# A fused long-convolution and expert layer on eight cores: another order for the loads, the weight quads and the convolutions of the first stretch

**Profile.** One profiled execution on the slowest core, in us unless ns is written; L12 is line 12 of the kernel. 1 busy time (PEld: TensorE's weight loads), 2 busy tenths in 40 slices (PEclk: granted clock), 3 DMA queues, 4 the chain that ended last, 5 costly groups with the idle time before them and its releaser, 6 DMA issues.

```text
span 2569.8 us, 28108 instructions; the slowest of 8 cores (2557.1 to 2569.8 us)
## 1 busy us (share of the span) xinstructions
PE 2261.2 (88%) x9928; PEld 1644.9 (64%) x9928; DVE 740.3 (29%) x1222; ACT 501.6 (20%) x797; POOL 767.2 (30%) x656
## 2 busy tenths in 40 slices
PE   1997558199999999999999999999999999987794
PEld 1785427187838378877657478878475578862283
DVE  2245234121241443132232442122322441120002
ACT  0100000232030322142110321241111230234302
POOL 3346466400060524031240712130322430220114
PEclk9898779599999999999999999999999999998797
DMA  7574656554425356555435356564334365434142
GB/s 155 180 221 139 180 174 211 178 166 132 141 85 167 95 176 189 172 156 156 140 93 150 118 171 187 170 165 144 115 113 133 99 198 172 152 77 108 45 151 49
DMA packets 223336, 374.12 MB, mean 146 GB/s; under 512 B 53552, under 2 KB 157760, under 8 KB 223200
## 3 DMA queue, kind: packets, MB, share of 16 engines
q1 hardware_dynamic: 198320, 293.12, 37.4%
q0 software_dynamic: 16144, 56.72, 8.3%
q10 hardware_dynamic: 8736, 22.48, 2.6%
HBM read 315.58 MB, written 56.69 MB: 145 GB/s over the span
## 4 chain that ended last, share of the span: by engine, by line
PE 75%; POOLq 4%; DMA 4%; POOL 4%; DVE 4%; issue 3%; ACT 2%; ACTq 1%; DVEq 1%; SPq 0%
PE pb L544 30%; PE pb L539 19%; PE pb L680 5%; PE pb L694 5%; PE pb L570 2%; PE pb L650 2%; PE pb L651 2%; PE pb L566 2%; PE pb L712 2%; DMA tw<-s_hb 1%; ACTq L1334 1%; PE pb L609 1%; PE pb L665 1%; PE pb L661 1%; POOLq L1471 1%
## 5 line engine op out<-in xcount | busy, mean ns | idle before, releaser
L544 PE MATMUL pb<-s_ring,s_m 128*128 128x256 f32 x3136 | 688.3, 380 | 1.7 <-ACT s_m L1299 1.7
L544 PEld LDWEIGHTS pb<-s_ring,s_m 128*128 128x128 f32 x3136 | 594.1, 190 | 91.5 <-issue 11.9
L539 PE MATMUL pb<-s_r,s_ring 128*128 128x256 f32 x1792 | 401.5, 381 | 5.3 <-ACT s_abc L1265 4.0
L539 PEld LDWEIGHTS pb<-s_r,s_ring 128*128 128x128 f32 x1792 | 335.4, 190 | 63.2 <-issue 20.2
L1291 ACT ACTIVATE s_hb<-pb,s_be 128x512 f32<-128x512 f32 x256 | 161.3, 684 | 682.5 <-PE pb L680 682.5
L1480 POOL TENSOR_TENSOR s_cv<-s_cv 128x512 f32<-128x512 f32 x64 | 82.0, 1281 | 643.3 <-DVE s_cv L982 643.2
L1470 POOL TENSOR_TENSOR s_st<-s_st,s_half 128x1 f32<-128x1 f32 (+1 forms) x80 | 60.9, 761 | 698.4 <-DVE s_st L939 698.4
L544 PE MATMUL pb<-s_ring,s_r 128*128 128x256 f32 x896 | 203.1, 383 | 2.0 <-DVE s_abc L907 2.0
L544 PEld LDWEIGHTS pb<-s_ring,s_r 128*128 128x128 f32 x896 | 167.9, 191 | 45.8 <-issue 24.4
L1243 ACT ACTIVATE s_u<-s_u,s_st 128x1024 f32<-128x1024 f32 x68 | 82.4, 1236 | 470.8 <-DMA s_u<-x 302.0
L680 PE MATMUL pb<-s_cont,s_ring 64*128 64x512 f32 x512 | 146.9, 658 | 17.2 <-DMA s_ring<-L_ffn_We 17.2
(11 more groups left out here) (163 smaller groups left out, 2276.6 us busy)
## 6 DMA issues: line engine op xcount, KB each, us to landing
s_ring<-tw SPq DMA_DIRECT2D x232, 512.0 KB, 3.9
s_ring<-L_attn_W_in SPq DMA_DIRECT2D x78, 512.0 KB, 5.6
s_ring<-L_ffn_enc_W SPq DMA_DIRECT2D x48, 512.0 KB, 4.2
s_ring<-L_ffn_dec_W SPq DMA_DIRECT2D x48, 512.0 KB, 4.2
s_ring<-L_ffn_We SPq DMA_DIRECT2D x32, 512.0 KB, 4.1
s_cv<-x SPq DMA_DIRECT2D x28, 512.0 KB, 6.8
tw<-s_hb POOLq DMA_DIRECT2D x24, 512.0 KB, 7.3
s_ring<-L_attn_W_out SPq DMA_DIRECT2D x24, 512.0 KB, 7.3
```

The costliest lines, as they stand in the source:

```text
L539: mm = pe.matmul(bank[:, c * 256:(c + 1) * 256], w[:, kc * 256 + c * 128:kc * 256 + c * 128 + 128], a[:, ka * 256:(ka + 1) * 256], start=f ...
L544: mm = pe.matmul(bank[:, c * 256:(c + 1) * 256], a[:, ka * 256 + c * 128:ka * 256 + c * 128 + 128], w[:, kc * 256:(kc + 1) * 256], start=f ...
```

**Timings so far.**

| | before |
|---|---|
| median of 3 runs | 2575.23 us (2572.07 to 2584.57) |
| profiled execution: its own time, span of its slowest core | 2571.34 us, 2569.8 us |
| PE busy, share of the span | 2261.2 us, 88% |
| GpSimd busy | 767.2 us, 30% |
| first 48 us: PE busy | 0.19 us |
| 48 to 76 us: PE busy | 17.55 us |
| 200 to 230, 230 to 260, 260 to 290 us: PE busy | 23.16, 23.93, 7.33 us |
| 440 to 460, 460 to 480 us: PE busy | 0.00, 0.00 us |
| 520 to 600 us: PE busy | 80.00 us |
| DMA over the span | 374.12 MB, mean 146 GB/s |

**Task.**

```python
def _layernorm(x): ...                       # over the 1024 columns

def attn(x):                                 # W_in 1024 x 3072, taps k0, k1: 1024 x 128
    proj = (layernorm(x) * gamma + beta) @ W_in + b_in    # -> v, x1, x2
    y = transpose(v)
    for i, kern in enumerate((k0, k1)):
        y = fft_conv(y, kern, T) * transpose(proj[i + 1])
    return x + transpose(y) @ W_out + b_out

def ffn(x):
    spikes = sigmoid(x @ enc_W + enc_b)      # 1024 -> 2048
    cont = spikes @ s2c_W + s2c_b            # -> 64, routed to 2 of 8 experts (64 -> 1024 -> 64)
    ...
    return layernorm(sigmoid(sigmoid(experts @ c2s_W + c2s_b) @ dec_W + dec_b))

x = x + layernorm(attn(layernorm(x)))
x = x + layernorm(ffn(layernorm(x)))
```

**Modification.** x and the identity are loaded first by SyncE's queue; the taps and the transform constants follow on ScalarE's queue behind the normalised x and its transposes. gamma and beta have a semaphore of their own, and half of the transposed x is written by VectorE. Taps and spectra are computed between projection slots of half 0. Six of GpSimd's quads are now loaded and stored by ScalarE's queue, the four of the decoder by SyncE's queue (three in the first encoder, in the tiles of x; one in the second quarter's projection); GpSimd only forms the sums. Of the second half's eight convolution units, four forward transforms and two inverse ones run inside half 1 of the projection.

```diff
+    SUMMED = [("out", g, 0) for g in range(2)] + [("enc", g, 0) for g in range(4)]
+    SUMMED += [("dec", g, j) for g in range(2) for j in range(2)]
+    def blocks_in(eng, n): ...
+            eng.dma_start(as_chunk(home(n)[m]), quarter(kind, g, i, j, sub)).then_inc(*dma("tw_in", n, m))
+    def sums_out(eng, n):
+        eng.wait_ge(*at("qsum", n))
+            eng.dma_start(tw[4 * quad + m], src).then_inc(*dma("tw_out%d" % quad, m))
 # SyncE
+        sp.dma_start(IDENT, dcI[:, :]).then_inc(*dma("ident"))
         for t in range(NTQ):
             sp.dma_start(utile(t), rows(0, t)).then_inc(*dma("x%d" % t, 0))
 ...
+                    if f == 0 and i in (2, 11, 19):        # chunks of the first encoder
+                        if n: sp.wait_ge(*every("tw_out%d" % QUADS[SUMMED[5 + n]]))
+                        else: ... (ln4 applied, x1 stored)
+                        blocks_in(sp, 6 + n)
+                    if f == 0 and i in (9, 17, 25):
+                        sums_out(sp, 6 + (9, 17, 25).index(i))
 ...
 # TensorE
-        (taps, spectra, then the transposes of all four tiles of x)
+        pe.wait_ge(*at("ident"))
+        for t in range(2):
             turn_xn(0, t, 0)
             turn_xn(0, t, 1)
 ...
+                        if h == 0 and n == 0:
+                            for t in (2, 3): turn_xn(0, t, 0); turn_xn(0, t, 1)
+                        if h == 0 and n in (5, 7):
+                            turn_taps((n - 5) // 2)
+                        if h == 0 and n in (9, 11, 13, 15):
+                            spectra((n - 9) // 4, (n - 9) // 2 % 2)
+                        if h == 1 and n % 2 == 0 and n < 16:
                             forward(0, 0, n // 2)
+                        if h == 1 and n % 2 == 1 and 5 <= n <= 19:
+                            inverse(0, 0, (n - 5) // 2)
+                        if h == 1 and n % 2 == 1 and n >= 17:
+                            forward(0, 1, (n - 17) // 2)
+                        if h == 1 and n in (21, 23):
+                            inverse(0, 1, (n - 21) // 2)
                     if h == 1:
-                        for u in range(8): ...
+                        for u in range(4, 8):
 ...
 # ScalarE
+        for t in range(NTQ):
+            normed("ln12", 0, t, utile(t), utile(t), 1).then_inc(*up("app", "xn", 0, t))
+            if t == 0:
+                ac.wait_ge(*at("gb", 1))
+            xn_turned(0, t, 0)
         (then the loads of cF, taps, cG, cJ)
 ...
+                        n = 3 * h + i
+                        if n:
+                            ac.wait_ge(*every("tw_out%d" % QUADS[SUMMED[n - 1]]))
+                        blocks_in(ac, n)
+                        if n < 5:
+                            sums_out(ac, n)
                         ac.wait_ge(*at("tw", PROJ[i], h))
 ...
 # GpSimd
-        (sum_load, sum_store and reuse, with its own DMA queue)
+        for n in range(3):
             for m in range(4):
                 sum_part(n, m)
+        for u in range(8):
             combine(0, 0, u)
+            if u in (0, 1, 4, 5):
+                sum_part(3 + u // 4, 2 * (u % 4))
+                sum_part(3 + u // 4, 2 * (u % 4) + 1)
         for u in range(8):
             combine(0, 1, u)
+            if u < 2:
+                sum_part(5, 2 * u)
+                sum_part(5, 2 * u + 1)
 ...
+                    if f == 0 and n in (4, 12, 20):
+                        for m in range(4):
+                            sum_part(6 + (n - 4) // 8, m)
```

More of the change, by code:

```diff
@@ L319, in home @@
     def home(n):
-        if n >= 6 and n % 2:
-            return [blk(s_m, i) for i in range(4)]
+        if n >= 6:
+            return [utile(t) for t in range(NTQ)]
         return [blk(s_hb, i) for i in range(3)] + [s_g]
@@ L439, in sync_program @@
                         for i, (g, pr) in enumerate(in_turn(3)):
+                            if a == 1 and h == 0 and i == 0:
+                                sp.wait_ge(*every("tw_out%d" % QUADS[SUMMED[8]]))
+                                blocks_in(sp, 9)
+                            if a == 1 and h == 0 and i == 7:
+                                sums_out(sp, 9)
                             if i == 12:
@@ L649, in forward @@
                 pe.wait_ge(*at("mul", a, h, u - 1))
+            elif a == 0 and h == 0:
+                pe.wait_ge(*at("kev", 1, 1, 1))
+            elif a == 0:
+                pe.wait_ge(*at("mul", 0, 0, 7))
             pe.matmul(pb[4][:, :], F_R, src, start=True, stop=True)
@@ L659, in inverse @@
                 pe.wait_ge(*at("gate", a, h, u - 1))
+            elif a == 0 and h == 1:
+                pe.wait_ge(*at("gate", 0, 0, 7))
             if cj == 0:
@@ L714, in c2s, with turn_taps @@
             mm.then_inc(*up("c2s_mm", f, n))
-        pe.wait_ge(*every("setup"))
-        for cj in range(2):
+        def turn_taps(cj):
+            if cj == 0:
+                pe.wait_ge(*every("setup"))
             for c in range(8):
-                mm = pe.transpose(pb[2 * cj + c // 4][:, (c % 4) * 128:(c % 4 + 1) * 128],
+                mm = pe.transpose(pb[4 + 2 * cj + c // 4][:, (c % 4) * 128:(c % 4 + 1) * 128],
                                   s_cv[:, cj * 1024 + c * 128:cj * 1024 + (c + 1) * 128], IDENT)
@@ L723, in tensor_program, with spectra @@
                     mm.then_inc(*up("taps_tp", cj, c // 4))
[L724 to L732, removed]
+        def spectra(cj, half):
+            pe.wait_ge(*at("taps_ev", 1, 1))
+            if cj or half:
+                pe.wait_ge(*at("kev", cj - (half == 0), 1 - half, 1))
+            rhs = s_cv[:, 2048 + cj * 1024 + half * 512:][:, 0:512]
+            pe.matmul(pb[4][:, :], F_R, rhs, start=True, stop=True)
+            pe.matmul(pb[5][:, :], F_I, rhs, start=True, stop=True).then_inc(*up("kfwd", cj, half))
+        pe.wait_ge(*at("ident"))
+        for t in range(2):
             turn_xn(0, t, 0)
@@ L965, in weight_sums, with taps_turned, spectra @@
                 dv.tensor_tensor(T4, ring[1, 0], T2, Alu.subtract).then_inc(*up("tw", kind, h))
+        def taps_turned(cj, half):
+            dv.wait_ge(*at("taps_tp", cj, half))
+            dv.tensor_copy(s_cv[:, 2048 + cj * 1024 + half * 512:][:, 0:512], pb[4 + 2 * cj + half][:, :]
+                           ).then_inc(*up("taps_ev", cj, half))
+        def spectra(cj, half):
+            dv.wait_ge(*at("kfwd", cj, half))
+            for part_ in range(2):
+                dv.tensor_copy(ksp(cj, part_, half), pb[4 + part_][:, :]).then_inc(*up("kev", cj, half, part_))
         def mul(a, h, u):
@@ L974, in mul @@
                 dv.wait_ge(*at("inv", a, h, u - 3))
+            if a == 0 and h == 1 and u == 0:
+                dv.wait_ge(*at("w", 0, 0, 7))
             if a + 1 < NQ and (u == 6 or (h == 1 and u == 1)):
@@ L1060, in vector_program @@
             stats("ln12", 0, t, utile(t))
[L1061 to L1070, removed]
+        dv.wait_ge(*at("gb", 1))
+        for t in range(NTQ):
+            to = blk(s_m, 2 * (t // 2) + 1)
+            dv.wait_ge(*at("tp_xn", 0, t, 7))
+            for kc in range(4, 8):
+                dv.tensor_scalar(to[:, (kc - 4) * 256 + (t % 2) * 128:][:, 0:128],
+                                 pb[7][:, (kc - 4) * 128:(kc - 3) * 128], s_gA[:, kc:kc + 1], s_bA[:, kc:kc + 1],
+                                 Alu.mult, Alu.add).then_inc(*up("xn_dv", 0, t, kc))
         for p in range(-1, NQ):
@@ L1110, in vector_program @@
                             weight_sums(i, h, n % 4)
-                        if h == 1 and n % 2 == 1 and n // 2 < 8:
-                            mul(0, 0, n // 2)
-                        if h == 1 and n % 2 == 0 and n >= 6 and n // 2 - 3 < 8:
-                            gate(0, 0, n // 2 - 3)
+                        if h == 0 and n in (5, 7):
+                            for half in range(2):
+                                taps_turned((n - 5) // 2, half)
+                        if h == 0 and n in (9, 11, 13, 15):
+                            spectra((n - 9) // 4, (n - 9) // 2 % 2)
+                        if h == 1 and n % 2 == 0 and n < 16:
+                            mul(0, 0, n // 2)
+                        if h == 1 and n % 2 == 1 and 5 <= n <= 19:
+                            gate(0, 0, (n - 5) // 2)
+                        if h == 1 and n % 2 == 1 and n >= 17:
+                            mul(0, 1, (n - 17) // 2)
+                        if h == 1 and n in (21, 23):
+                            gate(0, 1, (n - 21) // 2)
                     if h == 1:
-                        for u in range(8):
+                        for u in range(4, 8):
                             mul(0, 1, u)
-                            if u:
-                                gate(0, 1, u - 1)
+                            gate(0, 1, u - 2)
+                        gate(0, 1, 6)
                         gate(0, 1, 7)
@@ L1334, in load @@
             ac.dma_start(dst_, src).then_inc(*dma(sem, dst_.tensor.name, dst_.offset))
```

(28 more changed lines are left out.)

75 lines of the change are left out of this document (27 added, 48 removed).

**Estimate beforehand.** Before the first encoder, loads and GpSimd's in-line program bound the kernel; afterwards TensorE is nearly always busy. An earlier encoder gives 40 + 40 + 40 - 15 = 105 us, so 2470 us, range 2435 to 2515 us.

**Effect.** Run time went down by 3.0%.

| | before | after |
|---|---|---|
| ratio, 95% interval | 1 | 0.9699 [0.965, 0.9748] |
| times behind the ratio | 2572.07 to 2584.57 us | 2495.05, 2499.41, 2504.52 us |
| profiled execution, slowest core's span | 2569.8 us (core 3) | 2503.0 us (core 4) |
| fastest core's span in it | 2557.1 us | 2453.3 us (core 3) |
| mean granted clock, slowest and fastest core | 0.950, 0.953 | 0.937, 0.967 |

The kernel is 3.0% faster: 67 us between the two profiled spans (2569.8 - 2503.0). Ratios and medians leave out executions in which one half of the chip ran slower as a whole; in the last two experiments that was so in every execution, and those two are compared on cores 0 to 3.

The account below looks back on a forecast made before the run.

Parts of the forecast that it names:

- Start: Before the projection: x loaded first brings its first slot from 75.87 to near 25 us, less 10 us put back: 40 us gained.
- Middle: Projection and convolutions: TensorE's 38.0 and 25.5 us waits for GpSimd's sums shrink but do not vanish: 40 us gained.
- The danger that the forecast named: ScalarE's queue: serial quads, 45 us each, starve projection and convolutions; with ring stalls and late start 2600 us; slower chance 0.03.
- Output projection to encoder: After the output projection: without decoder quads ahead of GpSimd's layer norms, 32 us remain to the encoder: 40 us gained.
- Encoder: First encoder: weight chunks at 149 GB/s plus three quads at 115 GB/s come to the DMA limit: 15 us lost.
- The 274 GB/s that the forecast took for the limit: Memory rate seen in a stretch with full DMA engines, taken to bound the quads' traffic in projection and encoder.

Follow-up runs that it names:

- the last two experiments: On another chip, cores 0 to 3: changed kernel with six quads loaded and stored by GpSimd's queue again, 2495 us; changed kernel as it is, 2475 us.

**Why the prediction was right: four terms, and a fifth that it had not.**

The forecast was 2470 us from 105 us of gain: 40 at the start, 40 in the middle, 40 between output projection and encoder, 15 given back in the encoder. The kernel took 2495 to 2505 us, 3.0% less than before, inside the range of 2435 to 2515.

**The main cause.** A core at full clock gains 105 us (2562 to 2457 us), and the largest part is that GpSimd no longer loads, sums and stores the decoder's four weight quads ahead of the layer norms that TensorE waits for. TensorE's one long wait between the output projection and the encoder fell from 57.6 to 11.5 us; with these four quads alone put back on GpSimd it was 57.9 us again, and such cores took 66 us more. With the start alone undone they took 45 us more. (Both ran on a chip on which the kernel before was some 5 us slower.)

**Start, 40 us forecast: 50 from an earlier first matmul, 10 given back for the taps and spectra.** The projection begins 54 us earlier (75.9 to 21.5 us), because the first tile of x could be transposed from 14.5 us on. The taps and spectra take 10.3 us of TensorE inside the projection now. That leaves 44 us; with the start undone the encoder began 40 us later. This term was right in its parts and not only in its sum.

**Middle, 40 us forecast.** The mechanism held: the waits for GpSimd's convolution sums fell from 63.5 to 23.2 us, by just the 40 us counted. The stretch did not shorten by as much. Projection and tail (from its last matmul to the output projection) together shortened by 21.5 us on one core at full clock and by 14.1 on the other; with the 10.3 us that the forecast had charged to the start, 32 and 24. The term was too large by 8 to 16 us: new waits stand beside the old ones (for VectorE's part of the convolution 9.5 us in place of 4.6, for the first tiles of x 4.9 in place of 2.0), and two tiles' transposes now run inside the stretch. The danger that the forecast named, load, sum and store of each quad strictly in turn, is real: a round took 39.5 us, and with the six quads left out altogether TensorE was idle in the projection for 3.9 us in place of 22.6 and the projection took 219.8 us in place of 246. Whether the turn-taking costs this, the traffic or GpSimd's sums, no run separates. Moving the quads from GpSimd's queue to ScalarE's was worth 20 us: on one chip, with them back on GpSimd, the projection took 279.6 us in place of 243.8, TensorE's waits for the convolution sums were 41.6 us in place of 22.0, and the kernel was 20 us slower. On this the Trainium skill's page "DMA: Bandwidth & Descriptors", section "Issuing engines are not separate DMA queues", says that transfers started by different engines run on the same 16 DMA engines, and that another issuing engine saves only the time of issuing. The traces agree as far as bandwidth goes: in the first 620 us one core moved at most 373 GB/s over 10 us with the quads on ScalarE's queue and 382 with them on GpSimd's. They show a larger saving than issue time, though: what left the program that also holds the convolution's sums were the waits for landed stores, 56.0 us of GpSimd's time by 310 us, and 24.7 us at the drains inside these sums, 23.9 of them in three places right behind a load that GpSimd itself had issued. The kernel before shows both ahead of TensorE's longest wait there, 28.0 us: 20.2 us for a landed store, then 8.0 us at the drain behind the load. Beginning the second convolutions inside the projection was worth nothing: with them behind it the spans were 2458 us against 2457, the projection 10 us shorter and the tail 10 us longer.

**Output projection to encoder, 40 us forecast.** 46.8 us by the marks (74.3 to 27.5 us). Put back, the four quads cost more, 66 us, as GpSimd also issued two loads between steps of the second convolutions, and the steps behind them came 7.4 and 4.3 us late (from the projection's last matmul to the output projection 62 us passed with them and 45 without).

**Encoder, 15 us taken off.** 5.9 and 8.2 us on the two cores at full clock (158.7 to 164.6 and 166.9 us). The mechanism held, at about half the price: the DMA rate of the stage rose from 142 to 241 GB/s, and TensorE waited 4.5 us for weight chunks on the first of them (3.6 us at one place) where it had waited for none. The 274 GB/s that the forecast took for the limit is a mean of 30 us; over 10 us the same core moved up to 343 GB/s in the kernel before and 381 in the changed one.

**What was missing: the granted clock.** A core at full clock gained the 105 us of the forecast; that it is the same number owes something to luck, as the middle fell short by 8 to 16 us while the other three came out 2 to 9 us better than said. The kernel's time fell by 67 to 77 only. Every term took matmuls at the pace of the rows before, and that is the step that failed on the slowest core. In the changed kernel the slowest core spent most of 40 to 580 us at a granted clock of 0.81, a value between the levels of 1.2 and 2.4 GHz: 242 matmuls in 60 us where a core at full clock did 296. It ended 50 us behind that core (2503.0 against 2453.3), 25 of them by the encoder's start and 22 more by the end of that stage. The kernel's time is that of the slowest core, so one pair of cores at 0.81 is enough.

Whether the change brings it on isn't settled. For it speaks that in the changed kernel's own three executions ten of twelve pairs of cores had a mean clock below 0.96, where 0.966 is that of a pair without the loss, while in the one execution of the kernel before with recorded clocks none of four pairs was low. Against it speak the experiments, all on one other chip. With the start undone three of sixteen pairs were low, with only the second convolutions moved back two of twelve. With both parts kept, four of twelve were low where the six quads were left out and one of sixteen where the decoder's were put back; and the kernel before had five low pairs of 28, by the same step below its usual 0.95. That speaks for a matter of the chip or the hour, but the changed kernel as it is was not run there. On a further chip 0.81 came on every core, in short pieces all through the run. The Trainium skill's page "TensorE: Matmul & The Clock Gate", section "Seeing it yourself", describes a limiter at 13/16 of the clock for a whole die once three of its cores run dense matmuls, held while the load lasts. The level agrees with this trace's 0.81. The rule doesn't: cores 4 and 5 were at 0.81 from 50 us on while cores 6 and 7 of the same die were at 1.00 until 150 us, and in the kernel before all eight cores were busy for 490 of each 500 us between 700 and 2200 us, at 1.00.

**What to carry to other kernels.**

Look for work that stands in an in-order program ahead of what the critical engine waits for, though nobody needs it yet: the last store of the decoder's quads was issued at 481 us and they were not used before 931 us, and moving them was worth more than half of the gain. When a stage does not shorten though its waits did, split it into the critical engine's work and idle time in both kernels: here the idle time of the projection fell by 19 us and work of 22 us had moved in. Where several engines' steps on one buffer go strictly in turn, some idle time stays with them; a second buffer would be the thing to try, and was not tried here. And read a schedule's gain on cores at the same granted clock, in both kernels; the slowest core's time mixes it with the clock that its pair was granted.

**What the runs showed of the hardware that was not expected.**

- A third value of the granted clock: 0.81 on pairs of cores (0 and 1, 4 and 5, 6 and 7 in one execution of the changed kernel, 2 and 3 not), while PE was fully busy. The median projection matmul took 436 ns on core 4 against 379 on core 3. On core 4 it held from 50 to 200 us and ended there while PE was still fully busy.
- The two cores of a pair moved together in all profiles: in rows of 20 us the 0.81 begins and ends in the same row, or the next, on both.
- Chips differ: on one the kernel before took 2574 to 2606 us; on another, in three executions of seven, its better half took 2583 us and the other half, at a mean clock near 0.91, some 80 us longer.
